# Gate sums by a scan on VectorE in a new order of the tokens, with the work of each pair reordered on TensorE

**Profiler page.** How to read it: one execution, slowest core, us unless ns; L and a number is a source line. 1 busy time by engine, 2 the same in 40 slices (tenths; PEclk the granted TensorE clock), 3 DMA queues, 4 the chain that set the end, 5 groups by cost and what they waited for, 6 DMA issues and landing times. The chain is left out here.

```text
span 270.8 us, 6206 instructions
## 1 busy us (share of the span) xinstructions
PE 256.4 (95%) x1996; PEld 238.3 (88%) x1996; DVE 213.0 (79%) x458; ACT 175.2 (65%) x366; POOL 113.1 (42%) x143
## 2 busy tenths in 40 slices
PE   6569899999999999999999999999999999999994
PEld 6467788988979989889889789999999999999993
DVE  4647767887887778878876968489998989999963
ACT  4356757575875875676758731577786677768651
POOL 4403135145253453361511433276665765675500
PEclk9999999999999999999999999999999999999999
DMA  4558641102102102021001001694558393850211
GB/s 130 92 190 353 185 191 36 45 2 42 41 1 41 39 16 47 16 41 39 0 0 41 0 2 45 211 325 121 185 224 297 130 367 106 322 177 18 79 39 39
DMA packets 11522, 28.96 MB, mean 107 GB/s; under 512 B 1392, under 2 KB 6000, under 8 KB 11504
## 3 DMA queue, kind: packets, MB, share of 16 engines
q1 hardware_dynamic: 10736, 26.51, 28.4%
q0 software_dynamic: 768, 2.23, 4.8%
HBM read 24.54 MB, written 4.19 MB: 106 GB/s over the span
## 5 line engine op out<-in xcount | busy, mean ns | idle before, releaser
L494 POOL TENSOR_TENSOR e_lo<-raw,e_hi 128x512 fp32r<-128x512 f32 (+1 forms) x42 | 52.6, 1258 | 33.2 <-ACT e_hi L505 32.5
L1041 PE MATMUL bank<-x_hi,e_hi 128*128 (+1 forms) x176 | 49.2, 280 | 0.0
L1043 PE MATMUL bank<-x_hi,e_lo 128*128 (+1 forms) x176 | 48.9, 278 | 0.0
L1042 PE MATMUL bank<-x_lo,e_hi 128*128 (+1 forms) x176 | 48.9, 278 | 0.0
L505 ACT ACTIVATE e_hi<-raw 128x512 fp32r<-128x512 f32 (+2 forms) x96 | 46.9, 494 | 0.1
L505 ACT ACTIVATE o_hi<-og 128x256 fp32r<-128x256 f32 (+1 forms) x48 | 20.1, 419 | 23.3 <-DVE og L1011 23.1
L1041 PEld LDWEIGHTS bank<-x_hi,e_hi 128*128 128x128 f32 x176 | 33.1, 188 | 0.0
L1042 PEld LDWEIGHTS bank<-x_lo,e_hi 128*128 128x128 f32 x176 | 33.1, 188 | 0.0
L1043 PEld LDWEIGHTS bank<-x_hi,e_lo 128*128 128x128 f32 x176 | 33.0, 188 | 0.0
L1019 DVE TENSOR_TENSOR o_lo<-og,o_hi 128x256 fp32r<-128x256 f32 x40 | 28.7, 718 | 4.9 <-ACT o_hi L505 2.4
L990 DVE TENSOR_TENSOR e_lo<-raw,e_hi 128x256 fp32r<-128x256 f32 x42 | 32.3, 768 | 0.0
(11 more groups left out here) (128 smaller groups left out, 695.8 us busy)
## 6 DMA issues: line engine op xcount, KB each, us to landing
raw<-w SPq DMA_DIRECT2D x16, 768.0 KB, 5.3
raw<-w SPq DMA_DIRECT2D x8, 640.0 KB, 5.5
scratch<-Hres SPq DMA_DIRECT2D x16, 128.0 KB
sg<-scratch SPq DMA_DIRECT2D x8, 256.0 KB, 4.8
out<-v_sb SPq DMA_DIRECT2D x8, 256.0 KB, 4.4
raw<-w_attn SPq DMA_DIRECT2D x2, 512.0 KB, 6.7
raw<-w_attn SPq DMA_DIRECT2D x1, 528.0 KB, 3.8
raw<-w_o SPq DMA_DIRECT2D x1, 512.0 KB, 4.1
```

Source lines behind the costliest of these rows:

```text
L494: nc.gpsimd.tensor_tensor(e_lo[:, a:a + n], raw[1 - s][:, a:a + n], e_hi[:, a:a + n].bitcast(f32), ALU.subtract).then_inc(w13_lo_done, 1)
L1041: mm(out, wh, xh, start=k == 0, stop=False)
L1042: mm(out, wh, xl, start=False, stop=False)
L1043: last = mm(out, wl, xh, start=False, stop=k == n - 1)
```

**Old kernel.**

- time, median of 3 runs: 271.16 us (270.92 to 272.79)
- time of the profiled execution: 272.9 us, span 270.8 us
- busy: TensorE, VectorE, ScalarE, GpSimd: 256.4, 213.0, 175.2, 113.1 us
- idle TensorE in slices of 20 us: 0 to 20, 20 to 40, 140 to 160: 7.52, 1.31, 0.54 us
- idle TensorE in the five slices from 40 to 140: 0.16 to 0.20 us each
- granted TensorE clock: 1.00 in every slice
- matmuls of the gate sums (L1258): 64, 8.5 us busy

**Computes.**

```python
h = base_weight.T[x] + lora_A[x] @ lora_B                    # 16 sequences, 128 tokens, width 256
# attention on layernorm(h), 4 heads, dk 64, dv 128
gk = log_sigmoid(xn @ gk_w1 @ gk_w2 + gk_b2) / 16.0
Bcum = cumsum(gk, over the tokens of a chunk of 64)
qg = q * exp(Bcum) * scale;  kg = k * exp(-Bcum)
A = (qg @ kg.T) * causal;  o = A @ v + qg @ Hst              # Hst: state carried between the 2 chunks
o = o / rms(o) * g_norm_w * silu(xn @ Wg);  h = h + o @ Wo
# 8 experts, each on its own 16 positions of every sequence, on layernorm(h)
h = h + (silu(x @ w1[e]) * (x @ w3[e])) @ w2[e]
```

**Modification.**

- The gate sums leave TensorE: VectorE takes them in one scan over 520 elements. For this the first 64 tokens of a sequence are put in reverse order on the host (ids, output, and the order of the first four experts' weights), so that both halves count outward from the middle; the gate product is laid out with the tokens along the free axis, `keep` resets the scan at each border, and the mask of the first half is transposed.
- On TensorE the gate product and the rest of a step get a new order, and all loops there are written out. The second half of the output projection comes after the rank part (`lr`) and ahead of the gate product.
- Gathers go straight into `Hres`, whose rows now hold the 16 rank columns too; the second residual goes to a new buffer `h2`.
- GpSimd takes over `second_normed` and the low parts of `w2` of the first expert from VectorE. VectorE, ScalarE and GpSimd get new orders.

```diff
-        G = sb("G", [P, 2, TW])
...
-            with sp.Fori(0, NP) as j:
+                                 h2[:, t, :]).then_inc(h2_stored, 16)
+
+            with sp.Fori(0, NP - 1) as j:
                 store_h2(j)
+            sp.wait_ge(h2_done, NP)
+            for t in range(2):
+                sp.dma_start(scratch[:, NP - 1, t, :, :], Hres[:, 2 * NP - 2 + t, 0:D]).then_inc(h2_stored, 16)
...
-            select(7, cum_w[0:CHUNK, :], ALU.is_ge, -1.0 / GATE_NORM, 0, 1, -1)
-
-            select(8, cum_w[CHUNK:P, :], ALU.is_ge, 0.0, -CHUNK, 1, -1)
+
+            select(6, mask[0:CHUNK, 0:CHUNK], ALU.is_ge, 0.0, 0, -1, 1, CHUNK)
+
+            select(7, mask[CHUNK:P, :], ALU.is_ge, 0.0, -CHUNK, 1, -1)
+
+            pool.wait_ge(consts, 8)
+            nc.gpsimd.memset(keep[:, :].rearrange("p (b h n) -> p (b h) n", h=2, n=CHUNK + 1)[:, :, 0:1], 0.0).then_inc(consts, 1)
             pool.wait_ge(consts, 9)
             pool.wait_ge(ids_done, 3)
-            for t in range(2):
-                nc.gpsimd.indirect_dma_start(
-                    open_G[:, t, :], None, table,
-                    bass.IndirectOffsetOnAxis(ap=ids_ok[:, t:t + 1], axis=0)).then_inc(open_gathered[t], 16)
-
             def gather(j):
-                if on(j):
+                if j > 1:
                     for t in range(2):
-                        need(pool, gathered[t], 16 * (j - 1))
-                    nc.gpsimd.tensor_copy(ids_now[:, :], ids_ok[:, bass.ds(j * 2, 2)]).then_inc(ids_sel, 1)
-                    if not isinstance(j, int) or j > 1:
-                        pool.wait_ge(h_done, j)
-                    wait_apart(pool, ids_sel, j, pool_passed)
-                    for t in range(2):
-                        nc.gpsimd.indirect_dma_start(
-                            G[:, t, :], None, table,
-                            bass.IndirectOffsetOnAxis(ap=ids_now[:, t:t + 1], axis=0)).then_inc(gathered[t], 16)
+                        pool.wait_ge(gathered[t], 16 * (j - 1))
+                for t in range(2):
+                    nc.gpsimd.indirect_dma_start(
+                        Hres[:, 2 * j + t, :], None, table,
+                        bass.IndirectOffsetOnAxis(ap=ids_ok[:, 2 * j + t:2 * j + t + 1], axis=0)).then_inc(
+                            of(j, open_gathered[t], gathered[t]), 16)
+
+            gather(0)
+            gather(1)
...
+                cols = first2(c)
+                pool.wait_ge(w2_hi_done, c + 1)
+                nc.gpsimd.tensor_tensor(e_lo[:, cols], raw[0][:, cols], e_hi[:, cols].bitcast(f32),
+                                        ALU.subtract).then_inc(w2_lo_done, 1)
...
+            def second_normed(j):
+                need(pool, xt2_done, j)
+                wait_apart(pool, rstd2_done, j + 1, pool_passed)
+                for t in range(2):
+                    last = nc.gpsimd.tensor_scalar(
+                        xn2[:, t, :], h2[:, t, :], mv2[:, t, 0:1], rstd2[:, t:t + 1], ALU.subtract, ALU.mult)
+                last.then_inc(xn2_done, 1)
...
             def step(i):
...
+                en, bk, cc = i + 1, i - 1, i - 2
+                if i == 0:
+
+                    pool.wait_ge(wa_v_in, 16)
+                    pool.wait_ge(wa_g_in, 16)
+                if i + 2 < NP:
+                    gather(i + 2)
+                if on(cc):
+                    second_rstd(cc)
+                    second_normed(cc)
+                if on(bk):
+                    head_scales(bk, 0)
+                if on(en):
+                    first_rstd(en)
+                if on(bk):
+                    head_scales(bk, 1)
                 if first_chunk(i):
...
+                    split_first(cc)
+
...
+            def decays(j):
+                act.wait_ge(scan_done, j + 1)
+                need(act, qg_done, j)
+                need(act, kg_done, j)
+                sums = gk[:, :].rearrange("p (b h n) -> p b h n", h=2, n=CHUNK + 1)[:, :, :, 0:CHUNK]
+                factors = e_qk[:, :, :, :].rearrange("p (b h) w n -> p b (h w) n", h=2)
+                nc.scalar.activation(factors[:, :, 1:3, :], sums, ACT.Exp, scale=1.0 / GATE_NORM).then_inc(epos_done, 1)
+                nc.scalar.activation(factors[:, :, 0::3, :], sums, ACT.Exp, scale=-1.0 / GATE_NORM).then_inc(eneg_done, 1)
...
-                if on(fw) and not opened(fw):
-                    table_set(TABLE_LN_EXP)
-                if late(fw):
+                if on(fw):
                     log_sigmoid(fw)
+                    if opened(fw):
+                        v_copy(fw, 0)
                 if on(bk):
                     square(bk, 0)
+                    if not late(fw):
+                        square(bk, 1)
+                if on(fw):
+                    decays(fw)
+                if late(fw):
+                    square(bk, 1)
+                if on(fw) and not opened(fw):
+                    v_copy(fw, 0)
                 if on(cc):
                     x2_high(cc)
-                if on(fw) and not late(fw):
-                    log_sigmoid(fw)
+                table_set(TABLE_SILU)
+                if not late(fw):
...
             def log_sigmoid(j):
                 dve.wait_ge(ln_done, j + 1)
-                need(dve, cum_done, j)
-                nc.vector.scalar_tensor_tensor(gk[:, :, :].rearrange("p a b -> p (a b)"), z_ps[:, :], 0.0,
-                                               lsig[:, :], ALU.min, ALU.subtract).then_inc(gk_done, 1)
+                need(dve, eneg_done, j)
+                nc.vector.scalar_tensor_tensor(gk[:, :].rearrange("p (b n) -> p b n", n=SCAN)[:, :, 1:1 + S],
+                                               z_ps[:, :].rearrange("p (b n) -> p b n", n=S), 0.0,
+                                               lsig[:, :].rearrange("p (b n) -> p b n", n=S),
+                                               ALU.min, ALU.subtract).then_inc(gk_done, 1)
+
+            def running_sums(j):
+
+                dve.wait_ge(consts, 9)
+                wait_apart(dve, gk_done, j + 1, dve_passed)
+                nc.vector.tensor_tensor_scan(gk[:, :], keep[:, :], gk[:, :], 0.0, ALU.mult, ALU.add).then_inc(scan_done, 1)
+
+            def first_residual(j):
+                dve.wait_ge(lora_done, j + 1)
+                for t in range(2):
+                    dve.wait_ge(gathered[t], 16 * j)
+                rows = Hres[:, bass.ds(2 * j, 2), 0:D]
+                nc.vector.tensor_tensor(rows, rows,
+                                        lora_ps[:, :].rearrange("p (t d) -> p t d", t=2), ALU.add).then_inc(h_done, 1)
...
-                if on(cc):
-                    second_residual(cc)
-                    second_norm(cc)
                 parts = rank_parts(i)
                 if parts:
                     dve.wait_ge(lrx_hi_done, i + 2)
@@ -892,51 +930,38 @@
                 if isinstance(i, int) and i == 0:
                     wa_low(3, slice(WQK, WQKG))
                 if on(cc):
-                    second_normed(cc)
-                if on(en):
-                    j = en
-                    dve.wait_ge(lora_done, j + 1)
-                    for t in range(2):
-                        dve.wait_ge(gathered[t], 16 * j)
-                    nc.vector.tensor_tensor(Hres[:, bass.ds(2 * j, 2), :], G[:, :, 0:D],
-                                            lora_ps[:, :].rearrange("p (t d) -> p t d", t=2), ALU.add).then_inc(h_done, 1)
-                    need(dve, mv_done, j)
-                    wait_apart(dve, h_done, j + 1, dve_passed)
-                    norm(Hres, j, stats, mv, bn_done, mv_done, rstd_done, xn_done)
-
+                    second_residual(cc)
+                    second_norm(cc)
+                if opened(fw):
+                    first_residual(en)
+                    first_norm(en)
+                log_sigmoid(fw)
+                running_sums(fw)
                 if late(fw):
-                    log_sigmoid(fw)
+                    gated_qk(fw)
+                if on(en) and not opened(fw):
+                    first_residual(en)
                 if on(bk):
                     sums(bk, 0)
+                if on(en) and not opened(fw):
+                    first_norm(en)
+                if on(bk):
+                    sums(bk, 1)
+                    gated(bk, 0)
...
+                if on(bk):
+                    gated(bk, 1)
+                    o_low(bk, 0)
...
-                for t in range(2):
-                    last = mm(z_ps[:, t * D:(t + 1) * D], lr_x[0:LK, 1, t * S:(t + 1) * S], lr_w[0:LK, 1, :],
+                for m in range(KT):
+                    last = mm(z_ps[:, m * PT:(m + 1) * PT], lr_w[0:LK, 1, m * P:(m + 1) * P], lr_x[0:LK, 1, :],
                               start=True, stop=True)
...
+                        last = nc.tensor.transpose(lr_ps[0:RANK, 0, t * S:(t + 1) * S], Hres[:, bass.ds(2 * j + t, 1), D:TW].rearrange("p o r -> p (o r)"),
+                                                   ident[:, :])
...
+                if on(cc):
```

(146 more changed lines are left out.)

98 lines of the change are left out of this document (26 added, 72 removed).

**Outcome.** Change in run time: +1.5%.

The changed kernel takes 276.37 us (median of 4 runs, 275.86 to 278.01); the kernel before took 271.04 us beside it. The ratio on record is 1.015 (95% interval 1.011 to 1.019): 1.5% slower, clear of the scatter, where 265.2 us had been forecast.

A forecast was written before the change was run, and what follows sets the result against it. TensorE was taken to set the time through the pairs. From 271.2 us, 7.9 came off for gate sums; 1.4, 0.5 and 1 us of waits were added and 1 us of opening gain subtracted: 265.2 us, between 261.5 and 269.5.

The forecast's parts named there:

- the forecast had 1.9 us: Given back across the kernel: 1.4 us at gate products, 0.5 us last pair, 1 us other waits, less 1 us opening.
- Other new waits: 1 us: Allowance for new waits not named elsewhere in the sum: 1 us in all.
- 0.5 us more: End of the pairs: the last pair's scores wait on a chain longer by the scan, costing 0.5 us.
- TensorE sets the time in the middle: Through the pairs, TensorE is busy 19.80 of 20 us, so work leaving it comes off the time unless another chain becomes late.
- 0.99 us comes off each pair: Eight gate-sum matmuls leave TensorE in each pair, saving 0.99 us, for eight pairs 7.9 us.
- VectorE gives up about as much to GpSimd, and both have room: In the pairs, VectorE hands GpSimd about as much as the scan adds; busy 16.30 and 8.72 of 20 us.
- The scan's own price: The scan of 520 elements was put between 0.7 and 1.4 us.
- The wait ahead of the gate product: Gate product waits for ScalarE copies after half an output projection: about 0.2 us in each of seven pairs, 1.4 us.
- The opening gain of 1 us: Opening: earlier gathers remove most of a 1.9 us TensorE wait, but v and g weight loads end the next; 1 us gained.
- the slow case that had been considered: Scores late in every pair, over 1 us each, and instruction-load stalls: about 273 us; slower by over 1% given chance 0.06.

**Why the prediction was wrong.**

The main cause: what TensorE no longer had to compute (64 matmuls, 0.99 us a pair, 7.9 us) was lost again, and more, to waits and, in the opening, to a halved clock, because the new order left nothing to cover the waits in the first and the last pairs. In the traces 11.4 us came back where the forecast had 1.9 us. From the first scores to the second the kernel took 2.87 us more although one pair's gate sums had left, so 3.9 us came back; from the scores of the pair before the last to the experts 3.52 us more, so 4.5 us; the five pairs between gave only 2.09 of 4.95 us, so 2.9 us; the experts nothing. Mending the order of the last pair alone shortened the closing by 3.1 us in the trace and took the kernel from 1.015 to 1.0053 of the time before. It is the largest piece that a change of order alone shows.

The steps that failed are three terms of the sum. "Other new waits: 1 us" in all: these waits were 2.9 us in the middle and about 2 us behind the first scores. "0.5 us more" for the last pair: 4.5 us. And the clock, which stood in no term: 1.86 us.

**That TensorE sets the time in the middle was right; that 0.99 us comes off each pair was not.** The gate-sum matmuls took 0.99 us of each pair and all left, but the period fell only from 18.59 to 18.13 us. The forecast allowed 1 us in all for new waits; it was about 0.5 us in every pair. Most of it is one wait of 0.4 us for the second normalisation, which the change moved from VectorE (0.41 us an operation) to GpSimd (1.22 us, and 2.05 us for the one that runs beside the scan). With the scan cut to 8 elements that wait is gone, and the period is 17.66 us: 0.93 us less than before, nearly the 0.99 forecast. So "VectorE gives up about as much to GpSimd, and both have room" failed: the busy shares showed room, but the operation stood in a chain that TensorE waits for. Its price alone would have fitted: TensorE came for the result 2.90 us after GpSimd's start in the changed kernel, and two operations of 1.22 us are done 0.46 us before that. What broke it is the 0.8 us that the scan adds.

**The scan's own price was inside its bounds, its side effect was not in the sum.** 1.24 us, forecast 0.7 to 1.4. It reads two tiles of SBUF, and a GpSimd operation that starts beside it took 0.8 us longer in each pair. The Trainium skill says this on its page "SBUF — State Buffer", section "Who interferes with whom": a VectorE instruction with two inputs in SBUF contends with a GpSimd instruction that reads SBUF. The trace agrees, with 2.05 us against 1.22 us; the shorter scan removed it. At the first scores the scan also stands in the chain that sets them: it goes ahead of the exponentials, and they ahead of a table load and the copy of v. With the short scan TensorE's wait there was 1.0 us and not 2.11.

**The wait ahead of the gate product was sized from a pair in the middle.** It was put at 0.2 us in each of seven pairs, 1.4 us in all, since half an output projection leaves only that much of the copies uncovered. In the middle no row of waits for it appears at all. In the second pair there is no older pair to project and it is 1.49 us. That the sum of the term came out is luck. Just ahead of it stand 2.11 us before the first scores, for the copy of v on ScalarE behind a table load (and, hidden under it, for the scaled k), and 0.66 us for `x_lo`. Moving the gate product of that pair back behind q and k did not help: the stretch from the first scores to the second grew by 1.35 us, since the scan and all behind it on VectorE came late.

**The clock was left out.** In the whole trace before it stood at 1.00. In the trace after, TensorE waited 2.11 and 0.66 us, and from 30.5 to 37.2 us the granted clock was 0.50, which is 1.2 GHz; the wait of 1.49 us falls into this time. With matmuls of the identity in the waits it stayed at 2.4 GHz, and the stretch from the first scores to the second took 18.52 instead of 20.38 us: 1.86 of the 3.9 us. The Trainium skill names the mechanism on "TensorE: Matmul & The Clock Gate", section "What's actually happening": the clock is throttled by default and activity releases it. The trace agrees, with 1.00 from 30 to 38 us where the waits were filled against 0.56 to 0.59. In whole runs the gain is not clear of the scatter (ratio 1.0142 against 1.015). In the closing the clock took no part: there the trace has 1.00 throughout.

**The closing was put at 0.5 us and cost 4.5 us, 3.5 us net of the gate sums that left.** The forecast followed only the chain of the scan to the last scores. TensorE waited instead, ahead of the last half of v and of the last scores, for the copies of v, which stood on ScalarE behind squares, and these behind head sums that VectorE took after the scaled k (1.58 and 0.83 us of wait); and behind the scores VectorE stood 3.29 us ahead of the masks, for the low part of an older pair. Two further waits of 0.8 us stand there, for the masks and for the gated output. The scan does not set this chain: cut to 8 elements, it let the first of these copies of v start only 0.1 us earlier, counted from the scores of the pair before. With v copied earlier, the older pair's transposes directly behind the last scores and the masks ahead of the low part, 3.1 us came back; which of these edits gave how much was not measured.

**The opening gain of 1 us is not shown.** Up to the first scores the trace is 0.84 us shorter, near the forecast, but traces of the same opening lie 1.0 us apart, and 0.99 us of gate sums left this stretch too. The wait of 1.9 us before the rank transposes went, as forecast. What ended the next wait, of 2.11 us, was the copy of v and not the loads of weights.

**The written-out loops are not the cause.** The experts, all of whose TensorE loops are written out, took 98.76 us against 98.82, and no wait of TensorE's matmuls is put down to its own instructions. Nor did scaled k reach the scores late in every pair, the other half of the slow case that had been considered: no wait stands before the scores of the second to the seventh pair.

What stays open: no order was found that keeps all of the 0.93 us of each pair together with a mended closing. Taking the normalisation back to VectorE gave periods of 18.43 us, later transposes 18.29 us (a shared bank). With closing mended and waits filled together the kernel took 273.28 us, 1.0048 of the time before, so no kernel here is faster than the one before. Keeping the normalisation on GpSimd but out of the scan's time was not tried. The scan and the new order of the work were never tried apart either. About 2 us between the traces and the timed medians are not settled.

**What to carry to other kernels.**

When work leaves the engine that is the bottleneck, price the first and the last turn of the pipeline by themselves: what covers a wait in the middle is often the work of an older item that isn't there at the ends. Give an operation to an idle engine only after its duration there is known, also beside what will run on the other engines at that moment, and ask who waits for its result; a low busy share is no slack in a chain. Several waits close together on TensorE are to be counted with the half clock that can follow; it did in the opening here and did not in the closing.

**What the runs showed of the hardware.**

- A scan over 520 f32 elements on VectorE takes 1.24 us, where a plain two-input operation over 512 takes 0.69. The Trainium skill, page "DVE: opcode table, instruction layouts, handler registers and perf-mode slots", section "6. Datapath and trigger behaviour", says of this scan that it runs at half throughput; the trace, at 1.8 times the duration, roughly agrees.
- A `tensor_scalar` over 128x256 f32 takes 1.22 us on GpSimd and 0.41 us on VectorE; beside the scan 2.05 us.
- After waits of 2.1 and 0.7 us with 1.5 us of work between them, TensorE ran at 1.2 GHz from 30.5 to 37.2 us, with a further wait of 1.5 us in this time. Matmuls of no use put into the three waits kept it at 2.4 GHz. Waits of 1.6 and 0.8 us in the closing of the same trace left it at 2.4 GHz.
